# Transposes of stacked queries and keys placed singly between the products of the MLP, the second block of eight in a PSUM pair of its own

## The chip, the cores and the metric

The kernel runs on one core of one Trainium2 chip. The metric is the time of one execution in microseconds (us), as the device measures it, the median of several runs. Below, TensorE has two rows in the profile: PE for its matrix products and transposes, PEld for the loads of the stationary operand (128 columns of weights) that stand before each of them. VectorE is DVE, ScalarE is ACT, GpSimd is POOL.

## The reference

One block of a diffusion transformer over 8 sequences of 256 tokens and 288 features, 16 heads of 18, MLP width 1152, all in float32:

```python
def ln(z): return (z - mean(z)) * rsqrt(var(z) + 1e-6)          # over the last axis
sh_msa, sc_msa, g_msa, sh_mlp, sc_mlp, g_mlp = split(swish(c) @ w_mod + b_mod, 6)
...
q, k, v = heads((ln(x) * (1 + sc_msa) + sh_msa) @ w_qkv + b_qkv)
q, k = ln(q) * g_q, ln(k) * g_k                                  # per head, 18 features
o = softmax(q @ k.T * 18 ** -0.5) @ v
x = x + g_msa * (o @ w_proj + b_proj)
h = gelu_tanh((ln(x) * (1 + sc_mlp) + sh_mlp) @ w1 + b1)
return x + g_mlp * (h @ w2 + b2)
```

## The kernel before, in words

Each sequence is taken by a **pass** of a software pipeline. Every engine has its own instruction stream, written out by hand, and the streams are tied by counting semaphores. `passes` runs a body for p = 1, a hardware loop for p = 2 to 5, and a body for p = 6; sequences 0 and 7 have code of their own ahead and behind. In pass p TensorE does, in this order:

- the scores and weighted values of sequence p (`scores` L618, `values` L631), with the queries, keys and values of sequence p + 1 among them (`qkv`, recorded at L303 in `dense`),
- the back transposes of the attention output (`o_back`, L645 and L646) and its projection (`project`, L303),
- the MLP of sequence m = p - 1, in five units of two 128-wide tiles of the hidden layer (the fifth has one tile). `up(m, i)` makes unit i: seven products for each tile (`dense`, L303, 256 columns move). ACT then makes the GELU of it twice (L1032), DVE the low part (L1388), and `down(m, i)` multiplies it by the second weights: twelve products for a unit, 288 columns (L682). The two sums of `down` stay in PSUM banks 0 and 1 through all units,
- the **stack transposes** of sequence q = p + 1. Normalised queries and keys are split into a high and a low part and stacked in `qk_stack` (ACT L977, DVE L1319). `stack_transpose(q, n)` for block n = 0 to 3 makes eight transposes of 128 x 128 (L599): four of the queries, four of the keys. ACT and DVE copy them to `qT` and `kT` (`q_read` L989, `k_read` L1329, `last_q_read` L1335), which the next pass's scores read. All four blocks use PSUM bank 6 for queries and 7 for keys (`stack_bank`), so block n waits until block n - 1 has been read,
- the three layer-norm transposes for the next MLP (`ln_transpose(1, p, j)`, L567).

The part around the change is written in `mlp` and in its callback `behind`:

```python
for i in range(MU - 1):
    down(m, i)
    if i + 2 < MU:
        up(m, i + 2)
    behind(i)        # stack_transpose(p + 1, i); after block 2 also the ln_transposes
```

So a block of eight transposes stands after `up(m, 2)`, after `up(m, 3)`, after `up(m, 4)` and after `down(m, 3)`. The last unit, `down(m, 4)`, comes in the next pass behind its first scores. Blocks for sequences 0 and 1 are made before the passes start; the passes make the blocks of sequences 2 to 7, which is six passes with 32 stack transposes each. In the text "unit tile" is one 128-wide tile of a unit.

Of the kernel before, what the change touches and what calls it, by code (L numbers as in the profile page):

```python
# [33 lines left out]
P = 128  # L34
# [30 lines left out]
def dit_block(nc, x, condT, w_mod, b_mod, w_qkv, b_qkv, g_q, g_k, w_proj, b_proj, w1, b1, w2, b2,  # L65
# [4 lines left out]
    with ExitStack() as ctx:  # L70
# [156 lines left out]

        def stack_bank(q, n):

            return (6, 4, 2, 0)[n] if is_int(q, 0) else (0, 0, 3, 0)[n] if is_int(q, 1) else 6  # L230


        s_const = sem("constants_made")
# [58 lines left out]
            body(LAST - 1, False, True)  # L292


        def dense(pe, dst, hi, lo, tail, cols, act_moves):

            terms = [(hi(0), w_hi[:, 0, cols]), (hi(1), w_hi[:, 1, cols]),
                     (hi(0), w_lo[:, 0, cols]), (hi(1), w_lo[:, 1, cols]),
                     (lo(0), w_hi[:, 0, cols]), (lo(1), w_hi[:, 1, cols]),
                     (tail, w_tail[:, cols])]  # L300
            for n, (a, w) in enumerate(terms):
                lhsT, rhs = (w, a) if act_moves else (a, w)
                last = nc.tensor.matmul(dst, lhsT, rhs, start=(n == 0), stop=(n == len(terms) - 1))  # L303
            return last


# [198 lines left out]
        def _(pe):  # L505
# [73 lines left out]
                if parts[-1] == 1:  # L579
                    last.then_inc(s_qkv, 1)  # L580

            def stack_transpose(q, n):

                t, i = n // 2, n % 2
                pe.wait_ge(s_stack, q * TILES + t + 1)
                for c, s_done, read in ((0, s_stq, s_qT), (1, s_stk, s_kT)):
                    before = (3 + c) * q + n
                    if is_int(q, 0):
                        pe.wait_ge(s_mod, 2)
                        pe.wait_ge(s_v, TILES)  # L590
                        pe.wait_ge(s_qkn, TILES)
                    elif is_int(q, 1):
                        if n in (1, 3):
                            pe.wait_ge(read, before - (n == 3))
                    elif n > 0:
                        pe.wait_ge(read, before)
                    for k in range(4):
                        u = 4 * i + k
                        last = nc.tensor.transpose(  # L599
                            psum[:, stack_bank(q, n) + c, k * P:(k + 1) * P].bitcast(F32R),  # L600
                            qk_stack[:, t, c, 2 * u:2 * u + 2, :].rearrange("p h r -> p (h r)"), ident_r[:, :])
                    last.then_inc(s_done, 1)

            def scores(p, u):

# [49 lines left out]
            def unit_tiles(i):  # L655
                return range(2 * i, min(2 * i + 2, FT))

            def up_tile(m, f):
                i = f // 2
                if f % 2 == 0 and (i >= 2 or is_last(m)):  # L660
                    pe.wait_ge(s_gelu, MU * m + i - 1)
                last = dense(pe, psum[:, hidden_bank(m, i), (f % 2) * SEQ:(f % 2 + 1) * SEQ],
                             lambda k: xs_hi[1][:, k, :], lambda k: xs_lo[1][:, k, :], xs_tail[1][:, :],
                             slice(W_1 + f * P, W_1 + (f + 1) * P), True)
                if f % 2 or f == FT - 1:
                    last.then_inc(s_up, 1)

            def up(m, i):
                for f in unit_tiles(i):
                    up_tile(m, f)  # L670

            def down(m, i):
                pe.wait_ge(s_hs, MU * m + i + 1)
                slot = hidden_slot(m, i)
                for t in range(TILES):
                    dst = psum[:, down_bank(m, t), 0:H]
                    if i == 0:
                        nc.tensor.matmul(dst, ones_r[:, :], b2_rows[:, :], start=True, stop=False)
                    for f in unit_tiles(i):
                        tok = slice((f % 2) * SEQ + t * P, (f % 2) * SEQ + (t + 1) * P)  # L680
                        for n, (a, w) in enumerate(((hid_hi, w2_hi), (hid_hi, w2_lo), (hid_lo, w2_hi))):
                            last = nc.tensor.matmul(dst, a[:, slot, tok], w[:, f, :],  # L682
                                                    start=False, stop=(f == FT - 1 and n == 2))
                    if t == 0 and is_last(m) and i == MU - 1:
                        last.then_inc(s_down0, 1)
                last.then_inc(s_down, 1)

            def mlp(m, banks_read, between, behind):


                pe.wait_ge(s_xs[1], 3 * m + 3)
                up(m, 0)
                between()
                up(m, 1)
                pe.wait_ge(*banks_read)
                for i in range(MU - 1):
                    down(m, i)
                    if i + 2 < MU:
                        up(m, i + 2)
                    behind(i)  # L700


            def attn_transpose(p):
                pe.wait_ge(s_attn, GROUPS * p + GROUPS)
# [126 lines left out]
            def body(p, further, older):  # L831
                wait_for_scores(p)
                if older:
                    pe.wait_ge(s_xv[1], 3 * p)
                    pe.wait_ge(s_gelu, (p - 1) * MU)

                first_scores(p, older)
                pe.wait_ge(s_kT, 4 * p + 4)
                pe.wait_ge(s_qlast, p + 1)
                attention(p, older)  # L840
                qkv(p + 1, 1, (2, 0))
                o_back(p, 0)
                qkv(p + 1, 1, (1,))
                o_back(p, 1)

                def between():
                    project(p, 0)
                    project(p, 1)
                    pe.wait_ge(s_v, (p + 1) * TILES + TILES)

                def behind(i):

                    if i == 0:
                        pe.wait_ge(s_pg, (p + 1) * TILES)
                    stack_transpose(p + 1, i)
                    if i == 2:
                        pe.wait_ge(s_qkn, (p + 1) * TILES + TILES)
                        pe.wait_ge(s_v, (p + 1) * TILES + TILES)
                        pe.wait_ge(s_gelu, MU * (p - 1) + 4)
                        for j in range(3):  # L860
                            ln_transpose(1, p, j)

                if not older:
                    pe.wait_ge(s_w1, 1)
                    pe.wait_ge(s_w2, 1)
                pe.wait_ge(s_v, (p + 1) * TILES + 1)
                mlp(p - 1, (s_qkn, (p + 1) * TILES + 1), between, behind)

            passes(pe, body)

# [62 lines left out]
        def _(act):  # L933
# [191 lines left out]
            def body(p, further, older):  # L1125
                for u in range(UNITS):
                    exp(p, u)
                if is_int(p, 1):
                    for j in range(3):
                        modulate(1, 0, j)  # L1130
                qkv_read(p + 1, 0)
                o_read(p, 0)
                o_read(p, 1)
                qkv_read(p + 1, 1)
                load_table(ACT.Gelu_apprx_tanh)
                gelu(p - 1, 0)
                qk_high(p + 1, 0)
                gelu(p - 1, 1)
                gelu(p - 1, 2)
                q_read(p + 1, 0)  # L1140
                qk_high(p + 1, 1)
                gelu(p - 1, 3)
                q_read(p + 1, 1)
                gelu(p - 1, 4)
                q_read(p + 1, 2)
                for j in range(3):
                    modulate(1, p, j)
                load_table(ACT.Exp)
# [22 lines left out]
        def _(dve):  # L1171
# [406 lines left out]
            def body(p, further, older):  # L1578
# [59 lines left out]
                normalise(1, p, x2)  # L1638
                k_read(p + 1, 1)
                split_hidden(p - 1, 3)  # L1640
                split_hidden(p - 1, 4)
                k_read(p + 1, 2)
                if further:
                    dve.wait_ge(s_zT[1], 3 * (p + 1))
                    normalise(0, p + 2, x_ln)
# [67 lines left out]
```

## Time and profile before

| what | value |
|---|---|
| time of the runs, median (lowest, highest) | 347.45 us (347.44, 349.02) |
| profiled execution, own time | 347.06 us |
| its span, first to last instruction | 345.3 us |
| PE busy | 323.4 us, 94% of the span, 2806 instructions |
| PEld busy | 279.6 us, 81% |
| DVE, ACT, POOL busy | 266.2, 208.5, 64.0 us |
| all stack transposes, PE (L599) | 256, mean 254 ns of one |

A PE instruction's duration in these rows covers its whole way through the array (about 0.25 to 0.30 us), and instructions overlap; what one costs in a dense stretch is the distance between two starts. PEclk in the page is the granted clock of TensorE in tenths of full speed.

### The profile page before, as it was taken

The page shows a single profiled execution, that of the slowest core. Times are in us where ns is not written, and L with a number is a line of the kernel's source. Part 1 is how long each engine was busy: PE and PEld are TensorE (multiplying, and loading weights), DVE is VectorE, ACT ScalarE, POOL GpSimd, SP SyncE. Part 2 cuts the span into 40 slices and gives each one's busy share as a digit, 9 for nine tenths or more (in the row PEclk, how much of TensorE's full clock was granted, in tenths as well). Part 3 has the DMA queues.
Part 4 walks back from the last instruction along what each step waited for, and adds up shares of the span by engine and source line. Part 5 has one row for each costly group of instructions (what it writes and reads, how often), then busy time and mean ns, then how long its engine had stood idle before and what let it go on. Part 6 is the DMA issues. An engine that isn't in the chain of part 4 may idle for free.

```text
span 345.3 us, 8254 instructions
## 1 busy us (share of the span) xinstructions
PE 323.4 (94%) x2806; PEld 279.6 (81%) x2806; DVE 266.2 (77%) x751; ACT 208.5 (60%) x351; POOL 64.0 (19%) x155
## 2 busy tenths in 40 slices
PE   8986798768999999999999999999999999999995
PEld 7666357745899689977999699969996899779995
DVE  3988288798988888978897988888888887647343
ACT  1746375646376838594757656683769376974432
POOL 7002000100063004500270007100630053001000
PEclk9998889869999999999999999999999999999999
DMA  7991101100100310031002100030101001000010
GB/s 243 275 313 41 38 11 43 27 27 2 17 2 2 106 36 3 0 100 39 0 0 79 58 0 0 10 105 22 51 0 20 34 8 48 19 35 2 2 51 34
DMA packets 13163, 16.43 MB, mean 48 GB/s; under 512 B 1556, under 2 KB 11850, under 8 KB 13136
## 3 DMA queue, kind: packets, MB, share of 16 engines
q1 hardware_dynamic: 12830, 15.41, 15.4%
q10 hardware_dynamic: 306, 0.67, 0.7%
q8 instruction: 16, 0.26, 0.3%
q14 instruction: 11, 0.09, 0.1%
HBM read 13.69 MB, written 2.38 MB: 47 GB/s over the span
## 4 chain that ended last, share of the span: by engine, by line
PE 75%; DVE 12%; issue 5%; ACT 3%; DMA 2%; POOL 1%; DVEq 0%; SPq 0%; ACTq 0%
PE psum L303 29%; PE psum L682 16%; PE psum L631 9%; PE psum L618 6%; PE psum L599 6%; PE psum L567 3%; PE psum L515 2%; PE psum L707 2%; DMA x_ln<-in_x 2%; PE psum L645 1%; PE psum L541 1%; DVE w_lo L1453 1%; DVE arena L1392 1%; ACT qk_stack L977 1%; DVE qk_sum L1253 1%
## 5 line engine op out<-in xcount | busy, mean ns | idle before, releaser
L1007 ACT ACTIVATE arena<-psum 128x1024 f32<-128x1024 f32 x64 | 61.8, 1024 | 13.3 <-PE psum L618 13.0
L1032 ACT ACTIVATE arena<-psum 128x512 f32<-128x512 f32 (+1 forms) x40 | 22.1, 553 | 46.9 <-PE psum L303 45.4
L682 PE MATMUL psum<-w_hi,hid_hi 128*128 128x288 f32 x144 | 44.4, 308 | 0.0
L469 POOL TENSOR_TENSOR arena<-arena,gain 128x288 f32<-128x288 f32 x16 | 12.2, 761 | 172.8 <-DVE arena L1308 172.8
L682 PE MATMUL psum<-w_hi,hid_lo 128*128 128x288 f32 x144 | 42.4, 295 | 0.0
L682 PE MATMUL psum<-w_lo,hid_hi 128*128 128x288 f32 x144 | 42.4, 295 | 0.0
L1388 DVE TENSOR_TENSOR hid_lo<-arena,hid_hi 128x512 fp32r<-128x512 f32 (+1 forms) x40 | 25.8, 644 | 20.2 <-ACT hid_hi L1032 20.1
L631 PE MATMUL psum<-arena,v_ext 128*32 128x256 f32 x512 | 36.0, 401 | 0.0
L618 PEld LDWEIGHTS psum<-qT,kT 55*128 55x128 f32 x256 | 19.4, 194 | 17.5 <-issue 12.3
L618 PE MATMUL psum<-qT,kT 55*128 55x256 f32 x256 | 29.5, 332 | 4.2 <-issue 2.2
L599 PE MATMUL psum<-ident_r,qk_stack 128*128 128x128 f32 x256 | 27.0, 254 | 4.6 <-DVE qk_stack L1319 4.1
L599 PEld LDWEIGHTS psum<-ident_r,qk_stack 128*128 128x128 f32 x256 | 25.5, 145 | 5.4 <-issue 3.4
L303 PE MATMUL psum<-xs_hi_mlp,w_hi 128*128 128x256 f32 x144 | 29.7, 287 | 0.0
L956 ACT ACTIVATE arena<-psum 128x576 f32<-128x576 f32 x16 | 10.3, 651 | 32.0 <-PE psum L303 28.6
L303 PE MATMUL psum<-xs_lo_mlp,w_hi 128*128 128x256 f32 x144 | 28.9, 282 | 0.0
L303 PE MATMUL psum<-xs_hi_mlp,w_lo 128*128 128x256 f32 x144 | 28.6, 280 | 0.0
L682 PEld LDWEIGHTS psum<-w_hi,hid_hi 128*128 128x128 f32 x144 | 27.1, 188 | 0.8
L682 PEld LDWEIGHTS psum<-w_lo,hid_hi 128*128 128x128 f32 x144 | 27.1, 188 | 0.0
L682 PEld LDWEIGHTS psum<-w_hi,hid_lo 128*128 128x128 f32 x144 | 27.1, 188 | 0.0
L303 PEld LDWEIGHTS psum<-xs_hi_mlp,w_hi 128*128 128x128 f32 x144 | 22.5, 189 | 0.7 <-issue 0.4
L631 PEld LDWEIGHTS psum<-arena,v_ext 128*32 128x32 f32 x512 | 13.7, 112 | 10.8 <-issue 1.8
L1032 ACT ACTIVATE hid_hi<-psum 128x512 fp32r<-128x512 f32 (+1 forms) x40 | 22.0, 550 | 0.0
(159 smaller groups left out, 796.8 us busy)
## 6 DMA issues: line engine op xcount, KB each, us to landing
x_ln<-in_x SPq DMA_DIRECT2D x8, 288.0 KB, 2.9
arena<-in_x SPq DMA_DIRECT2D x8, 288.0 KB, 2.9
out<-arena SPq DMA_DIRECT2D x7, 288.0 KB, 2.2
arena<-in_w SPq DMA_DIRECT2D x1, 1296.0 KB
arena<-in_w SPq DMA_DIRECT2D x1, 1152.0 KB
arena<-gate_scratch SPq DMA_DIRECT2D x8, 144.0 KB, 3.5
gate<-gate_scratch SPq DMA_DIRECT2D x8, 144.0 KB, 3.0
arena<-in_w_qkv SPq DMA_DIRECT2D x2, 432.0 KB, 6.4
```

The costliest lines, as they stand in the source:

```text
L303: last = nc.tensor.matmul(dst, lhsT, rhs, start=(n == 0), stop=(n == len(terms) - 1))
L469: nc.gpsimd.tensor_tensor(q_gained[:, t, :].rearrange("p (h d) -> p h d", d=HD), qk_norm[:, t, 0:H].rearrange("p (h d) -> p h d", d=HD), g ...
L515: last = nc.tensor.matmul(dst, silu[0:rows, k, :], raw[0:rows, k, i * H:(i + 1) * H], start=(k == 0), stop=(k == 2))
L567: last = nc.tensor.transpose(psum[0:rows, bank, at + t * P:at + (t + 1) * P], z[:, t, j * P:j * P + rows], ident[:, :])
L599: last = nc.tensor.transpose(psum[:, stack_bank(q, n) + c, k * P:(k + 1) * P].bitcast(F32R), qk_stack[:, t, c, 2 * u:2 * u + 2, :].rearran ...
L618: last = nc.tensor.matmul(psum[:, two + j, kt * SEQ:(kt + 1) * SEQ], kT[rows, u, kt * P:(kt + 1) * P], qT[rows, u, :], start=True, stop=True)
L631: last = nc.tensor.matmul(psum[32 * c:32 * c + 32, 4 + g % 2, 0:SEQ], v_ext[:, kt, 4 * g + c, :], prob[:, u % 4, j * 2 * SEQ + kt * SEQ:j ...
L682: last = nc.tensor.matmul(dst, a[:, slot, tok], w[:, f, :], start=False, stop=(f == FT - 1 and n == 2))
L956: nc.scalar.activation(squares[:, t, :].rearrange("p (c n) -> p c n", c=2), psum[:, 3 * t:3 * t + 2, 0:H], ACT.Square).then_inc(s_sq, 1)
L1007: nc.scalar.activation(prob[:, u % 4, :].rearrange("p (c n) -> p c n", c=2), psum[:, score_bank(u):score_bank(u) + 2, :], ACT.Exp).then_in ...
L1032: last = nc.scalar.activation(dst[:, slot, 0:n], psum[:, hidden_bank(m, i), 0:n], ACT.Gelu_apprx_tanh)
L1388: nc.vector.tensor_tensor(hid_lo[:, slot, 0:n], hidden[:, slot, 0:n], hid_hi[:, slot, 0:n], ALU.subtract).then_inc(s_hs, 1)
```

## The change

The blocks are no longer eight transposes in a row. `stack_transpose` is cut into single steps (`stack_step`), and `dense` and `down` take a callback that is called behind each product. Block 0 goes into `up(m, 2)` and block 1 into `up(m, 3)`: one transpose behind the last product of the first unit tile, and one behind each of the seven products of the second. Block 2 goes into `down(m, 2)` and block 3 into `down(m, 3)`: one behind each of the last eight of twelve products. Block 1 gets PSUM banks 3 and 4 instead of 6 and 7; its wait for the reading of block 0 falls away, and instead it waits until the queries and keys in banks 3 and 4 have been normalised. The layer-norm transposes, which use banks 4, 5 and 3, now wait until block 1 has been read. ACT and DVE read block 2 before the GELU and the low part of unit 4, not behind them.

```diff
-            return (6, 4, 2, 0)[n] if is_int(q, 0) else (0, 0, 3, 0)[n] if is_int(q, 1) else 6
+            return (6, 4, 2, 0)[n] if is_int(q, 0) else (0, 0, 3, 0)[n] if is_int(q, 1) else (6, 3, 6, 6)[n]
...
-        def dense(pe, dst, hi, lo, tail, cols, act_moves):
+        def dense(pe, dst, hi, lo, tail, cols, act_moves, behind=None):
...
                 last = nc.tensor.matmul(dst, lhsT, rhs, start=(n == 0), stop=(n == len(terms) - 1))
+                if behind:
+                    behind(n)
...
-            def stack_transpose(q, n):
+            def stack_step(q, n, step):
+
+                t, i, c, k = n // 2, n % 2, step // 4, step % 4
+                s_done, read = ((s_stq, s_qT), (s_stk, s_kT))[c]
+                if step == 0:
+                    pe.wait_ge(s_stack, q * TILES + t + 1)
+                if k == 0:
...
-                    elif n > 0:
-                        pe.wait_ge(read, before)
+                    elif n == 1:
+                        pe.wait_ge(s_qkn, q * TILES + TILES)
+                    elif n >= 2:
+                        pe.wait_ge(read, before - (n == 2))
+                u = 4 * i + k
+                last = nc.tensor.transpose(
+                    psum[:, stack_bank(q, n) + c, k * P:(k + 1) * P].bitcast(F32R),
+                    qk_stack[:, t, c, 2 * u:2 * u + 2, :].rearrange("p h r -> p (h r)"), ident_r[:, :])
+                if k == 3:
                     last.then_inc(s_done, 1)
...
+            def up_with_stack(m, i, q, n):
+
+                up_tile(m, 2 * i, lambda step: stack_step(q, n, 0) if step == 6 else None)
+                up_tile(m, 2 * i + 1, lambda step: stack_step(q, n, step + 1))
...
+            def down_with_stack(m, i, q, n):
+                down(m, i, lambda step: stack_step(q, n, step - 4) if step >= 4 else None)
...
+                down(m, 0)
+                pe.wait_ge(s_pg, q * TILES)
+                up_with_stack(m, 2, q, 0)
+                down(m, 1)
+                up_with_stack(m, 3, q, 1)
+                down_with_stack(m, 2, q, 2)
+                up(m, 4)
+                pe.wait_ge(s_gelu, MU * m + 4)
+                pe.wait_ge(s_qT, 3 * q + 2)
+                pe.wait_ge(s_kT, 4 * q + 2)
+                for j in range(3):
+                    ln_transpose(1, p, j)
+                down_with_stack(m, 3, q, 3)
```

How PE's order moves at two places. First the end of `up(m, 2)` and the start of `down(m, 1)` in the body of p = 1; `xs_..._mlp` are the activations of the MLP, `hid_..` the hidden layer, L303 is `dense`. Before:

```order
L303 MATMUL psum<-xs_tail_mlp,w_tail 128x256
L303 MATMUL psum<-xs_hi_mlp,w_hi 128x256 x2
L303 MATMUL psum<-xs_hi_mlp,w_lo 128x256 x2
L303 MATMUL psum<-xs_lo_mlp,w_hi 128x256 x2
L303 MATMUL psum<-xs_tail_mlp,w_tail 128x256
L599 MATMUL psum<-ident_r,qk_stack 128x128 [waits qk_stack_ready,proj_gated]
L599 MATMUL psum<-ident_r,qk_stack 128x128 x7
L682 MATMUL psum<-w_hi,hid_hi 128x288 [waits hidden_split]
```

The same place of the change, where the transposes stand at L604 and the down products at L697:

```order
L303 MATMUL psum<-xs_tail_mlp,w_tail 128x256
L604 MATMUL psum<-ident_r,qk_stack 128x128 [waits qk_stack_ready]
L303 MATMUL psum<-xs_hi_mlp,w_hi 128x256
L604 MATMUL psum<-ident_r,qk_stack 128x128
L303 MATMUL psum<-xs_hi_mlp,w_hi 128x256
...
L303 MATMUL psum<-xs_tail_mlp,w_tail 128x256
L604 MATMUL psum<-ident_r,qk_stack 128x128
L697 MATMUL psum<-w_hi,hid_hi 128x288 [waits hidden_split]
```

Every one of the eight transposes now has a product before and behind it, where seven of the eight had a transpose behind them. Second, on PE too, from `up(m, 4)` to the middle of `down(m, 3)` before, where block 2 stands behind the one unit tile of `up(m, 4)` and block 3 (not shown) behind the last product of `down(m, 3)`:

```order
L303 MATMUL psum<-xs_tail_mlp,w_tail 128x256
L599 MATMUL psum<-ident_r,qk_stack 128x128 [waits qT_written,qk_stack_ready]
L599 MATMUL psum<-ident_r,qk_stack 128x128 x3
L599 MATMUL psum<-ident_r,qk_stack 128x128 [waits kT_written]
L599 MATMUL psum<-ident_r,qk_stack 128x128 x3
L567 MATMUL psum<-ident,z 128x128 [waits gelu_done,z_ready_mlp,v_read,qk_normalised]
```

And in the change, from the fifth product of `down(m, 2)` on:

```order
L697 MATMUL psum<-w_lo,hid_hi 128x288
L604 MATMUL psum<-ident_r,qk_stack 128x128 [waits qT_written,qk_stack_ready]
L697 MATMUL psum<-w_hi,hid_lo 128x288
...
L604 MATMUL psum<-ident_r,qk_stack 128x128
L303 MATMUL psum<-xs_hi_mlp,w_hi 128x256 [waits gelu_done]
...
L303 MATMUL psum<-xs_tail_mlp,w_tail 128x256
L569 MATMUL psum<-ident,z 128x128 [waits kT_written,z_ready_mlp,qT_written,gelu_done]
```

Block 2 has moved ahead of `up(m, 4)` by one unit tile and into `down(m, 2)`, and the layer-norm transposes now follow `up(m, 4)` directly.

## Rows read from the trace of the kernel before

**Rows 1.** The page: busy time of PE and PEld, granted clock in 40 slices.
```profile
PE 323.4 (94%) x2806; PEld 279.6 (81%) x2806; DVE 266.2 (77%) x751; ACT 208.5 (60%) x351; POOL 64.0 (19%) x155
...
PEclk9998889869999999999999999999999999999999
```

**Rows 2.** Windows, one pass: length, busy PE, PEld, DVE, ACT, POOL, clock, DMA share, GB/s.
```profile
150.30:186.80 36.50, 36.27 (x336) 32.21 (x335) 31.11 (x91) 24.07 (x41) 8.47 (x20) 1.00 0.11 32
```

**Rows 3.** PE's waits, 113 to 296 us, then the chain that ended last, 174 to 188 us.
```profile
PE psum L618 <- DVE arena L1392: 0.9, 4, 0.3
by line: PE psum L682 44.0%; PE psum L303 29.7%; PE psum L599 18.2%; PE psum L567 4.9%; PE psum L618 4.8%
```

**Rows 4.** Timeline, PE, block 0 of one pass: start, us, engine, line, operation, count.
```profile
174.38 0.39 PE L303 MATMUL psum<-xs_hi_mlp,w_hi 128*128 128x256 f32 x2
174.62 0.40 PE L303 MATMUL psum<-xs_hi_mlp,w_lo 128*128 128x256 f32 x2
175.92 0.28 PE L303 MATMUL psum<-xs_tail_mlp,w_tail 98*128 98x256 f32 x1
176.05 0.80 PE L599 MATMUL psum<-ident_r,qk_stack 128*128 128x128 f32 x8
176.68 0.37 PE L682 MATMUL psum<-w_hi,hid_hi 128*128 128x288 f32 x1
```

**Rows 5.** Timeline, PEld, the same place.
```profile
176.65 0.19 PEld L682 LDWEIGHTS psum<-w_hi,hid_hi 128*128 128x128 f32 x1
176.76 0.19 PEld L682 LDWEIGHTS psum<-w_lo,hid_hi 128*128 128x128 f32 x1
176.89 0.19 PEld L682 LDWEIGHTS psum<-w_hi,hid_lo 128*128 128x128 f32 x1
```

**Rows 6.** Timeline, PE and PEld, blocks 1, 2 and 3 of the same pass.
```profile
180.02 0.80 PE L599 MATMUL psum<-ident_r,qk_stack 128*128 128x128 f32 x8
180.73 0.19 PEld L682 LDWEIGHTS psum<-w_lo,hid_hi 128*128 128x128 f32 x1
183.15 0.79 PE L599 MATMUL psum<-ident_r,qk_stack 128*128 128x128 f32 x8
184.46 0.19 PEld L682 LDWEIGHTS psum<-w_lo,hid_hi 128*128 128x128 f32 x1
185.92 0.30 PE L682 MATMUL psum<-w_hi,hid_lo 128*128 128x288 f32 x1
186.05 0.80 PE L599 MATMUL psum<-ident_r,qk_stack 128*128 128x128 f32 x8
```

**Rows 7.** Other transposes with a product behind: groups, timeline PE, timeline PEld.
```profile
L707 PE MATMUL psum<-ident,arena 128*128 128x128 f32 x56 | 7.3, 273 | 0.4 <-DVE arena L1346 0.4
161.73 1.04 PE L707 MATMUL psum<-ident,arena 128*128 128x128 f32 x8
162.49 0.30 PEld L303 LDWEIGHTS psum<-w_hi,xs_hi_qkv 128*128 128x128 f32 x2
```

**Rows 8.** Timeline, PE, first three of a block; then the line L599, 130 to 180 us.
```profile
139.40 0.38 PE L599 MATMUL psum<-ident_r,qk_stack 128*128 128x128 f32 x3
L599 PE MATMUL psum<-ident_r,qk_stack x40: 222/248/283, 139.4 to 176.6; 128*128 128x128 f32 x40
```

**Rows 9.** Timeline, PE, block 1 of the first two passes.
```profile
106.44 0.46 PE L599 MATMUL psum<-ident_r,qk_stack 128*128 128x128 f32 x4
107.11 0.54 PE L599 MATMUL psum<-ident_r,qk_stack 128*128 128x128 f32 x4 [0.21 <-DVE kT L1329]
143.37 0.94 PE L599 MATMUL psum<-ident_r,qk_stack 128*128 128x128 f32 x8
```

**Rows 10.** Timeline, DVE and ACT, what the moved transposes wait for and what follows.
```profile
173.94 0.94 DVE L1319 TENSOR_TENSOR qk_stack<-arena,qk_stack 128x288 fp32r<-128x288 f32 x2
179.97 0.81 DVE L1319 TENSOR_TENSOR qk_stack<-arena,qk_stack 128x288 fp32r<-128x288 f32 x2
187.52 1.94 ACT L1007 ACTIVATE arena<-psum 128x1024 f32<-128x1024 f32 x2 [0.17 <-PE psum L618]
```

More of the change, by code:

```diff
@@ L580, in qkv @@
                     last.then_inc(s_qkv, 1)
-            def stack_transpose(q, n):
-                t, i = n // 2, n % 2
-                pe.wait_ge(s_stack, q * TILES + t + 1)
-                for c, s_done, read in ((0, s_stq, s_qT), (1, s_stk, s_kT)):
+            def stack_step(q, n, step):
[4 more added lines that the diff above has]
+                if k == 0:
                     before = (3 + c) * q + n
@@ L594, in stack_transpose @@
                             pe.wait_ge(read, before - (n == 3))
-                    elif n > 0:
-                        pe.wait_ge(read, before)
[L597 to L601, printed above, removed]
+                    elif n == 1:
[7 more added lines that the diff above has]
+                if k == 3:
                     last.then_inc(s_done, 1)
+            def stack_transpose(q, n):
+                for step in range(8):
+                    stack_step(q, n, step)
             def scores(p, u):
@@ L656, in unit_tiles, with up_tile @@
                 return range(2 * i, min(2 * i + 2, FT))
-            def up_tile(m, f):
+            def up_tile(m, f, behind=None):
                 i = f // 2
@@ L663, in up_tile @@
                              lambda k: xs_hi[1][:, k, :], lambda k: xs_lo[1][:, k, :], xs_tail[1][:, :],
-                             slice(W_1 + f * P, W_1 + (f + 1) * P), True)
+                             slice(W_1 + f * P, W_1 + (f + 1) * P), True, behind)
                 if f % 2 or f == FT - 1:
@@ L670, in up, with down @@
                     up_tile(m, f)
-            def down(m, i):
+            def up_with_stack(m, i, q, n):
+                up_tile(m, 2 * i, lambda step: stack_step(q, n, 0) if step == 6 else None)
+                up_tile(m, 2 * i + 1, lambda step: stack_step(q, n, step + 1))
+            def down(m, i, behind=None):
                 pe.wait_ge(s_hs, MU * m + i + 1)
@@ L683, in down @@
                                                     start=False, stop=(f == FT - 1 and n == 2))
+                            if behind:
+                                behind(6 * t + 3 * (f % 2) + n)
                     if t == 0 and is_last(m) and i == MU - 1:
@@ L686, in down @@
                 last.then_inc(s_down, 1)
[L688 to L700, printed above, removed]
+            def down_with_stack(m, i, q, n):
+                down(m, i, lambda step: stack_step(q, n, step - 4) if step >= 4 else None)
             def attn_transpose(p):
@@ L844, in body @@
                 o_back(p, 1)
[L846 to L861, printed above, removed]
                 if not older:
@@ L865, in body @@
                     pe.wait_ge(s_w2, 1)
-                pe.wait_ge(s_v, (p + 1) * TILES + 1)
-                mlp(p - 1, (s_qkn, (p + 1) * TILES + 1), between, behind)
+                m, q = p - 1, p + 1
+                pe.wait_ge(s_v, q * TILES + 1)
+                pe.wait_ge(s_xs[1], 3 * m + 3)
+                up(m, 0)
+                project(p, 0)
+                project(p, 1)
+                pe.wait_ge(s_v, q * TILES + TILES)
+                up(m, 1)
+                pe.wait_ge(s_qkn, q * TILES + 1)
+                down(m, 0)
[11 more added lines that the diff above has]
+                down_with_stack(m, 3, q, 3)
             passes(pe, body)
@@ L1143, in body @@
                 q_read(p + 1, 1)
+                q_read(p + 1, 2)
                 gelu(p - 1, 4)
-                q_read(p + 1, 2)
                 for j in range(3):
@@ L1640, in body @@
                 split_hidden(p - 1, 3)
+                k_read(p + 1, 2)
                 split_hidden(p - 1, 4)
-                k_read(p + 1, 2)
                 if further:
```

## The prediction

> **What bounds the kernel now.** The page comes first: PE is busy for 94% of the span, and its granted clock is full, 2.4 GHz, in every slice but five, all in the first quarter [rows 1]. Next the windows, cut by pass: from the second pass on a pass takes 36.5 us, PE is busy in 36.27 of them, DVE in 31 and ACT in 24 [rows 2]. Then the waits of PE and the chain that ended last: over five passes PE waits only 0.9 us in all, and around the change the chain is PE's own instructions, one behind the other [rows 3]. So TensorE's own pace sets the time there, and what the change is worth is the price of a stack transpose in a dense stretch: in a row with others before, single among products after. This is read from starts in the timeline, PE and PEld side by side.
>
> **How the rows read.** Products of an MLP unit tile start 0.12 us apart (two pairs, 174.38 and 174.62) [rows 4], those of `down` 0.13 us (176.76 to 176.89) [rows 5]. In a dense stretch the load for the next product starts when a product starts, never a second one ahead. The first product behind a block has a row from 176.68 that is 0.37 us long, where one in a stream has about 0.29, so its real start is 0.08 later, at 176.76; that is also where the next load begins [rows 4, 5]. Its own load began at 176.65. So a product's load takes 0.11 us until the product can start. Among products this hides behind 0.12 or 0.13 us of streaming; behind a transpose, with only 128 columns to move, it does not.
>
> **Price before, one pass.** Block 0: from its first transpose at 176.05 to the real start of the product at 176.76, 0.71 us for eight [rows 4, 5]. Block 1: 180.02 to 180.73, 0.71 [rows 6]. Block 2 has six layer-norm transposes behind it: 183.15 to 184.46, 1.31 us [rows 6]. Plain float32 transposes of this shape cost 0.11 each: eight L707 span 1.04, less one duration of 0.27, over seven distances [rows 7]. So 1.31 less 6 x 0.11 is 0.65 for block 2. Block 3: the eighth starts at 186.05 + 0.80 - 0.25 = 186.60 (0.25 is the median duration) [rows 6, 8]. That makes 0.55 for seven; the eighth is followed by the next pass's scores before and after, so it is left out of both sums. In all 2.62 us for 31 transposes, 0.085 each.
>
> **Price after.** From product to transpose nothing is gained or lost: 175.92 to 176.05 and 185.92 to 186.05 are 0.13 us, what a product would have taken [rows 4, 6]. The transpose's load hides behind the product. But the load of the product behind it can start only with the transpose itself, and takes 0.11. Two places show this step. Behind block 0 it is 176.65 to 176.76 [rows 5]. Behind L707 the last transpose starts at 161.73 + 1.04 - 0.27 = 162.50, the product's load at 162.49, and the next load, hence the product, at 162.49 + 0.30 - 0.19 = 162.60: 0.11 [rows 7]. No row shows one stack transpose alone between two products, so this is bounded. Below: behind a product the second and third transpose follow after (0.38 - 0.25) / 2 = 0.065 us [rows 8], as if the product's load were as short as theirs. Above: 0.115 by the digits of the rows, and 0.01 if each change from product to transpose costs what 0.13 in place of 0.12 would mean [rows 4]: 0.125. I take 0.112, because a product's load, wherever its length can be seen, took 0.11. Then 31 x 0.112 = 3.47 us, 0.85 more per pass, and 6 x 0.85 = 5.1 us over the six passes. The bounds are 31 x 0.065 = 2.0 (six passes: -3.6) and 31 x 0.125 = 3.9 (+7.5).
>
> The Trainium skill, TensorE: Matmul & The Clock Gate, section Back-to-back issue gap, speaks against this: in a stream of load and product pairs it gives a sustained 81 ns per product at 128 columns, wherever the pair stands. By that figure, as an estimate, 31 x 0.081 = 2.5 us, 0.1 less per pass. The trace agrees with it inside a block (0.085) and not for L707 (0.11).
>
> **The bank pair.** Block 1 no longer waits for the reading of block 0. In the first pass the fourth transpose starts at 106.44 + 0.46 - 0.25 = 106.65 and the fifth at 107.11: 0.46 where 0.085 is normal, 0.38 lost. In the second pass the block's row is 0.94 long, in later ones 0.80: 0.14 lost [rows 6, 9]. In the other four passes nothing is lost. So the banks give back 0.52 us in all.
>
> **What moves earlier.** Block 0 starts one unit tile earlier, at about 175.21 (halfway from 174.38 to 176.05). The second low part it needs ends at 173.94 + 0.94 = 174.88, 0.33 earlier [rows 4, 10]. Block 2 starts one unit tile and several products earlier. With block 0 inside, `down(m, 1)` starts at 176.05 + 0.90 = 176.95. Then come 3.26 us (176.76 to 180.02), block 1 with 0.90, and five products of 0.13: 181.76. The low parts for block 2 end at 179.97 + 0.81 = 180.78, 0.98 earlier; ACT, which feeds them, may be pushed back by the 0.90 of block 0, still within that [rows 6, 10]. I cost both at nothing. If this cover is gone, PE stands in `down(m, 2)`, and everything behind waits. ACT and DVE only exchange two reads with work on unit 4. Of the exponentials that follow, the row says that ACT stood idle for 0.17 us until the scores came [rows 10], so ACT is ready when PE is, if only just; reading block 2 before the last GELU takes one read off its path between that GELU and the exponentials, and moving blocks 2 and 3 shortens PE's path there as well.
>
> **The sum.** +5.1 - 0.5 = +4.6 us. The profiled execution took 347.06 us (span 345.3 and 1.76 around it), so 351.7; the runs' median is 347.45, which would give 352.05. I forecast 351.9, slower by 1.3%. What a measurement here can tell from no change is about 0.5%, 1.7 us.
>
> **Rivals.**
> - *The load is hidden after all.* PE brings the product's load in ahead, and a single transpose costs only its own 0.065 us. For it: transposes behind a product do follow this fast [rows 8]. Against: no row shows a product's load in under 0.11, nor one that starts before the instruction ahead has started [rows 5, 7]. Price: -3.6 - 0.5, so 343.0, faster. It decides as soon as the real start of a product lies less than about 0.085 us behind its transpose.
> - *A flat price.* A transpose costs its 0.085 us anywhere, because what limits it is its own load. Price: 31 x 0.085 = 2.64, no change per pass; only the 0.5 us of the banks is won, 346.6. Against: its load is hidden behind the product ahead, and the next load is another's.
> - *A late input on top.* Block 2 or the first exponentials start too early or too late by some 0.3 us in every pass, 6 x 0.3 = 1.8 us on top: 353.5. For it: block 0 has 0.33 to spare [rows 10]. Against: block 2 has 0.98 before ACT's delay, and PE's own delay gives DVE time.
>
> **How the numbers follow.** Dearer single transposes, without new waits, 0.70; with new waits 0.07; the flat price 0.10; the hidden load 0.13. The first has a range of its own: 0.105 to 0.12 per transpose is +3.8 to +6.6 before the banks, 350.4 to 353.2. The range 346.5 to 353.9 leaves out the hidden load and the ends of the others, not quite 2 in 10. Faster by over 0.5% (under 345.7) is the hidden load, 0.13; within it the flat price, 0.10; slower (over 349.2) the rest, 0.77.
>
> **What would show it.** In the changed trace, starts in the second unit tile of `up(m, 2)` should alternate: 0.12 from product to transpose, 0.11 back, and the load of each such product should begin with the transpose. A pass should take 36.5 + 0.85 = 37.35 us with no new wait. The gap in block 1 of the first pass should be gone. The prediction is wrong if a product follows its transpose in 0.085 or less, if PE's wait list names DVE L1319 or the exponentials of ACT for some 0.3 us per pass, or if the granted clock falls below full speed after the first quarter, which would make all distances twice as long.

## The result and the profile after

The changed kernel takes **352.93 us** (median of 4 runs, 351.93 to 353.94), the kernel before 348.24 us beside it (347.44 to 349.23): a ratio of 1.0133, 95% interval [1.0082, 1.0185]. It is slower, by 4.7 us.

The page of the profiled run (353.81 us) answers to [rows 1]:

```profile
span 352.0 us, 8254 instructions
PE 328.9 (93%) x2806; PEld 284.0 (81%) x2806; DVE 266.9 (76%) x751; ACT 208.6 (59%) x351; POOL 64.1 (18%) x155
PEclk9998869869999999999999999999999999999999
L604 PE MATMUL psum<-ident_r,qk_stack 128*128 128x128 f32 x256 | 49.4, 234 | 4.6 <-DVE qk_stack L1327 4.2
```

As many instructions as before, the same two counts on PE and PEld, full clock after the first quarter: nothing was added, and the time is longer. One pass in the windows of the changed kernel (first score of p = 3 to first score of p = 4) answers to [rows 2]:

```profile
153.50:190.90 37.40, 37.17 (x335) 33.05 (x333) 31.25 (x90) 24.18 (x41) 8.48 (x20) 1.00 0.11 32
```

PE is still busy in all but 0.23 us of the pass, at full clock. Its waits over five passes (116 to 302 us) answer to [rows 3]:

```profile
PE psum L628 <- DVE arena L1400: 0.9, 4, 0.2
```

It is the same single wait, with the same 0.9 us. So the longer pass holds no new wait; PE's own instructions take longer. PE's timeline in the second unit tile of `up(m, 2)`, the place of [rows 4]:

```profile
178.16 0.40 PE L303 MATMUL psum<-xs_lo_mlp,w_hi 128*128 128x256 f32 x2
178.40 0.28 PE L303 MATMUL psum<-xs_tail_mlp,w_tail 98*128 98x256 f32 x1
178.52 0.22 PE L604 MATMUL psum<-ident_r,qk_stack 128*128 128x128 f32 x1
178.58 0.33 PE L303 MATMUL psum<-xs_hi_mlp,w_hi 128*128 128x256 f32 x1
178.75 0.22 PE L604 MATMUL psum<-ident_r,qk_stack 128*128 128x128 f32 x1
178.81 0.34 PE L303 MATMUL psum<-xs_hi_mlp,w_hi 128*128 128x256 f32 x1
```

And PEld at the same place, which answers to [rows 5]:

```profile
178.42 0.14 PEld L604 LDWEIGHTS psum<-ident_r,qk_stack 128*128 128x128 f32 x1
178.52 0.19 PEld L303 LDWEIGHTS psum<-xs_hi_mlp,w_hi 128*128 128x128 f32 x1
178.66 0.14 PEld L604 LDWEIGHTS psum<-ident_r,qk_stack 128*128 128x128 f32 x1
```

Read the two together. A transpose starts every 0.23 us, where products alone start every 0.12: 0.11 more for each transpose. A product's row stands 0.06 behind its transpose's, but it is 0.33 us long instead of 0.28, so its real start is 0.05 to 0.06 later, at about 178.64; the next load begins at 178.66 and agrees. The product's load begins at 178.52, with the transpose, and the product starts 0.11 to 0.12 later, when that load has come in. The transpose itself would have been through in about 0.065 [rows 8]. The rest is PE standing still behind a load, and the profile counts it as busy.

The passes can be measured by their first scores. PE's timeline has them for p = 1 and for p = 7, before and then after:

```profile
71.46 0.62 PE L618 MATMUL psum<-qT,kT 55*128 55x256 f32 x6 [0.29 <-DVE kT L1329]
...
296.08 0.51 PE L618 MATMUL psum<-qT,kT 55*128 55x256 f32 x4
```

```profile
73.72 0.58 PE L628 MATMUL psum<-qT,kT 55*128 55x256 f32 x2 [0.29 <-DVE kT L1337]
...
302.82 0.50 PE L628 MATMUL psum<-qT,kT 55*128 55x256 f32 x4
```

The six passes take 224.62 us before and 229.10 after, 4.48 more. A little of the first pass is decided ahead of the change: its back transposes start 20.29 us behind its first score before and 20.14 after, where the order of work is still the same.

```profile
91.75 0.51 PE L645 MATMUL psum<-ident_r,o_split 128*128 128x128 f32 x4 [0.42 <-DVE arena L1354]
```

```profile
93.86 0.51 PE L655 MATMUL psum<-ident_r,o_split 128*128 128x128 f32 x4 [0.42 <-DVE arena L1362]
```

Without these 0.15 us the six passes are 4.63 longer. The spans of the two profiled runs differ by 6.7; 2.26 of that lies ahead of p = 1, where the order of work is the same in both. The windows of that stretch, before and then after, show a lower granted clock (column after POOL: 0.93, then 0.91):

```profile
0.00:71.40 71.40, 58.53 (x420) 44.96 (x420) 51.51 (x150) 39.18 (x67) 11.43 (x33) 0.93 0.43 123
```

```profile
0.00:73.70 73.70, 59.07 (x420) 44.39 (x420) 51.64 (x150) 39.17 (x67) 11.45 (x33) 0.91 0.43 119
```

Runs of one and the same kernel differ by some 2 us, and this stretch can account for that: the change's two runs with a mean granted clock of 0.975 and 0.976 took 351.93 and 352.05 us, those with 0.971 and 0.964 took 353.81 and 353.94. The middle passes (p = 3 to 5) of one run repeat within 0.06 us. So the experiments below are read by the pass first, and by the timed runs second.

### The profile page after: what moved, and what is told of

Its sections match the earlier page's. It is cut to its first block, busy times and chain, and to the rows that moved or that the text cites. A ratio compares the mean times of both kernels' runs of the same rounds, so it can differ in the third digit from the quotient of the medians.

```text
span 352.0 us, 8254 instructions
## 1 busy us (share of the span) xinstructions
PE 328.9 (93%) x2806; PEld 284.0 (81%) x2806; DVE 266.9 (76%) x751; ACT 208.6 (59%) x351; POOL 64.1 (18%) x155
## 4 chain that ended last, share of the span: by engine, by line
PE 80%; DVE 10%; issue 4%; ACT 3%; DMA 2%; DVEq 0%; SPq 0%; ACTq 0%
PE psum L303 33%; PE psum L697 18%; PE psum L641 9%; PE psum L628 6%; PE psum L604 5%; PE psum L569 3%; PE psum L517 2%; DMA x_ln<-in_x 2%; PE psum L712 2%; PE psum L655 1%; DVE w_lo L1461 1%; PE psum L543 1%; DVE arena L1400 1%; ACT qk_stack L985 1%; PE psum L693 1%
## 5 line engine op out<-in xcount | busy, mean ns | idle before, releaser
L604 PE MATMUL psum<-ident_r,qk_stack 128*128 128x128 f32 x256 | 49.4, 234 | 4.6 <-DVE qk_stack L1327 4.2
L697 PE MATMUL psum<-w_hi,hid_hi 128*128 128x288 f32 x144 | 45.6, 316 | 0.0
L697 PE MATMUL psum<-w_hi,hid_lo 128*128 128x288 f32 x144 | 44.3, 307 | 0.0
L697 PE MATMUL psum<-w_lo,hid_hi 128*128 128x288 f32 x144 | 43.7, 304 | 0.0
L604 PEld LDWEIGHTS psum<-ident_r,qk_stack 128*128 128x128 f32 x256 | 33.3, 143 | 5.1 <-issue 3.5
L641 PE MATMUL psum<-arena,v_ext 128*32 128x256 f32 x512 | 36.8, 408 | 0.2 <-ACT arena L1015 0.2
L303 PE MATMUL psum<-xs_hi_mlp,w_hi 128*128 128x256 f32 x144 | 31.9, 298 | 0.0
L303 PE MATMUL psum<-xs_lo_mlp,w_hi 128*128 128x256 f32 x144 | 30.9, 291 | 0.0
L303 PE MATMUL psum<-xs_hi_mlp,w_lo 128*128 128x256 f32 x144 | 30.8, 290 | 0.0
L697 PEld LDWEIGHTS psum<-w_hi,hid_hi 128*128 128x128 f32 x144 | 27.1, 188 | 0.8
L697 PEld LDWEIGHTS psum<-w_lo,hid_hi 128*128 128x128 f32 x144 | 27.1, 189 | 0.0
L697 PEld LDWEIGHTS psum<-w_hi,hid_lo 128*128 128x128 f32 x144 | 27.0, 188 | 0.0
L1337 DVE CAST kT<-psum 128x512 fp32r<-128x512 f32 x30 | 20.6, 687 | 5.1 <-PE psum L604 5.1
L303 PEld LDWEIGHTS psum<-xs_hi_mlp,w_hi 128*128 128x128 f32 x144 | 23.2, 189 | 0.7 <-issue 0.4
```

The lines of the kernel that those rows point to most:

```text
L604: last = nc.tensor.transpose(psum[:, stack_bank(q, n) + c, k * P:(k + 1) * P].bitcast(F32R), qk_stack[:, t, c, 2 * u:2 * u + 2, :].rearran ...
L641: last = nc.tensor.matmul(psum[32 * c:32 * c + 32, 4 + g % 2, 0:SEQ], v_ext[:, kt, 4 * g + c, :], prob[:, u % 4, j * 2 * SEQ + kt * SEQ:j ...
L697: last = nc.tensor.matmul(dst, a[:, slot, tok], w[:, f, :], start=False, stop=(f == FT - 1 and n == 2))
L1337: nc.vector.tensor_copy(kT[:, 4 * i:4 * i + 4, t * P:(t + 1) * P], psum[:, stack_bank(q, n) + 1, :].rearrange("p (u n) -> p u n", u=4)).th ...
```

## The experiments

Three theories of the 0.11 us: **A**, the exposed load (the next product's load starts only with the transpose, takes 0.11, and 128 moving columns do not cover it); **B**, a fixed price for each change between a transpose and a product; **C**, a single transpose is slow by itself. The pass below is always the one from p = 4 to p = 5, the difference of two start times of first scores; before it is 36.52 us, after 37.38:

```profile
186.78 0.50 PE L618 MATMUL psum<-qT,kT 55*128 55x256 f32 x4
...
223.30 0.50 PE L618 MATMUL psum<-qT,kT 55*128 55x256 f32 x4
```

```profile
190.94 0.61 PE L628 MATMUL psum<-qT,kT 55*128 55x256 f32 x6
...
228.32 0.61 PE L628 MATMUL psum<-qT,kT 55*128 55x256 f32 x6
```

| kernel | pass, us | median, us | before beside it | ratio [95%] |
|---|---|---|---|---|
| the change | 37.38 | 352.93 | 348.24 | 1.0133 [1.0082, 1.0185] |
| bank pair alone | 36.52 | 347.22 | 347.52 | 0.9982 [0.9952, 1.0012] |
| change, 96 weight columns | 36.67 | 348.34 | 347.46 | 1.0014 [0.9984, 1.0043] |
| change, 64 weight columns | 35.99 | 344.39 | 347.46 | 0.9910 [0.9880, 0.9941] |
| change, plain products | 37.37 | 356.81 | 347.46 | 1.0258 [1.0185, 1.0331] |
| blocks, plain products | 37.32 | 354.76 | 347.46 | 1.0199 [1.0064, 1.0334] |
| change, in pairs | 36.87 | 349.30 | 347.52 | 1.0054 [1.0023, 1.0086] |
| change, 256 moving columns | 37.59 | 352.91 | 347.52 | 1.0144 [1.0080, 1.0207] |
| blocks, block 2 woven | 36.39 | 346.97 | 347.52 | 0.9984 [0.9952, 1.0016] |

The rows of plain products and of 256 moving columns rest on two runs each.

### The bank pair alone

The kernel before, with blocks of eight where they were, and block 1 in banks 3 and 4:

```diff
-            return (6, 4, 2, 0)[n] if is_int(q, 0) else (0, 0, 3, 0)[n] if is_int(q, 1) else 6
+            return (6, 4, 2, 0)[n] if is_int(q, 0) else (0, 0, 3, 0)[n] if is_int(q, 1) else (6, 3, 6, 6)[n]
...
-                    elif n > 0:
-                        pe.wait_ge(read, before)
+                    elif n == 1:
+                        pe.wait_ge(s_qkn, q * TILES + TILES)
+                    elif n >= 2:
+                        pe.wait_ge(read, before - (n == 2))
...
+                        pe.wait_ge(s_qT, 3 * (p + 1) + 2)
+                        pe.wait_ge(s_kT, 4 * (p + 1) + 2)
                         for j in range(3):
                             ln_transpose(1, p, j)
```

> The kernel before with block 1 in banks 3 and 4 and with the waits that belong to it, the blocks of eight left as they were. Both theories: the 0.38 us and the 0.14 us that block 1 of the first two passes lost are won, later passes stay at 36.52 us; 0.5 us in all, 0.15%, ratio 0.9985. A rival: the layer-norm transposes, which now wait until block 1 is read, lose it again; then the ratio is 1.000 and PE's wait list names that read.

Block 1 of the first pass, in PE's timeline of this kernel, which answers to [rows 9]:

```profile
108.05 0.80 PE L601 MATMUL psum<-ident_r,qk_stack 128*128 128x128 f32 x8
```

Where there were two rows with a wait of 0.21 us between them, there is one row of normal length. The first pass takes 41.57 us (42.14 before), the second 36.55 (36.66), the later ones 36.52 as before. The trace shows 0.68 us won in two passes, but 0.16 of it lies ahead of block 1: here too the back transposes of the first pass start 20.13 us behind its first score (20.29 before). That leaves 0.52 for the banks. The waits that the layer-norm transposes got cost nothing: PE's wait list names no place that the kernel before does not have. The interval of the timed runs holds both this gain and nothing. The rest of the change, which is above all the single transposes, thus carries the whole loss.

### Fewer weight columns behind each transpose

If the load is what PE stands behind, a shorter load must give the time back. In the changed kernel, 28 products of a pass that follow a stack transpose load only 96, or only 64, of their 128 columns (the diff is that with 64; `narrow` is set for the second unit tile):

```diff
+                to = dst
+                if narrow:
+                    lhsT, to = lhsT[:, 0:64], dst[0:64, :]
-                last = nc.tensor.matmul(dst, lhsT, rhs, start=(n == 0), stop=(n == len(terms) - 1))
+                last = nc.tensor.matmul(to, lhsT, rhs, start=(n == 0), stop=(n == len(terms) - 1))
...
+                            rows = 64 if behind and 6 * t + 3 * (f % 2) + n >= 5 else P
-                            last = nc.tensor.matmul(dst, a[:, slot, tok], w[:, f, :],
+                            last = nc.tensor.matmul(dst[0:rows, :], a[:, slot, tok.start:tok.start + rows], w[:, f, :],
```

> The changed kernel, but the 28 products per pass that stand behind a transpose within their unit load only 96 of their 128 weight columns (the last 32 rows of those results are left out). Theory A, exposed load: what stands between a transpose and the product behind it is that product's load, 0.108 us for 128 columns, in proportion to the columns. With 96 it is 0.081 + 0.003, so a pass (37.38 us in the changed kernel) shortens by 28 x 0.029 = 0.8 to 36.57 us. Theory B, a fixed price for each change between transposing and multiplying: 37.38 us. Theory C, a single transpose takes 0.11 us by itself: 37.38 us.

> The same with 64 of 128 weight columns (half of the rows of those results left out). A: the load would be 0.054 us, less than the 0.065 that the transpose itself takes, so transpose to product falls to 0.065 and a pass to 37.38 - 28 x 0.048 = 36.04 us. B and C: 37.38 us. If a load of 64 columns costs something of its own that 128 does not, the pass is longer than A says and the starts will show where.

PE's timeline with 64 columns, and the pass of that kernel:

```profile
176.35 0.22 PE L607 MATMUL psum<-ident_r,qk_stack 128*128 128x128 f32 x1
176.41 0.28 PE L306 MATMUL psum<-xs_hi_mlp,w_hi 128*64 128x256 f32 x1
176.53 0.22 PE L607 MATMUL psum<-ident_r,qk_stack 128*128 128x128 f32 x1
...
187.33 0.62 PE L631 MATMUL psum<-qT,kT 55*128 55x256 f32 x6
...
223.32 0.62 PE L631 MATMUL psum<-qT,kT 55*128 55x256 f32 x6
```

The product's row has its normal 0.28 us again, so it starts where its row starts, 0.06 behind the transpose, and the pair takes 0.18 instead of 0.23. With 96 columns the pair takes 0.205, from four pairs, and the product follows in 0.09 (a row 0.06 behind, and 0.03 longer):

```profile
178.72 0.22 PE L607 MATMUL psum<-ident_r,qk_stack 128*128 128x128 f32 x1
178.78 0.31 PE L306 MATMUL psum<-xs_hi_mlp,w_hi 128*96 128x256 f32 x1
...
179.54 0.22 PE L607 MATMUL psum<-ident_r,qk_stack 128*128 128x128 f32 x1
```

The passes took 36.67 (A: 36.57) and 35.99 (A: 36.04), in either case within 0.1 of what the exposed load gives. The load itself is shorter by 0.02 to 0.03 us for each 32 columns left out, in PEld's rows with 96 and then with 64 columns (0.19 us with 128):

```profile
178.72 0.16 PEld L306 LDWEIGHTS psum<-xs_hi_mlp,w_hi 128*96 128x96 f32 x1
```

```profile
176.53 0.13 PEld L306 LDWEIGHTS psum<-xs_hi_mlp,w_hi 128*64 128x64 f32 x1
```

The number of changes from one kind to the other, the transposes, and the 256 columns that move are as they were. A narrower load also makes a result of fewer rows, but the product itself does not stream faster for it: from product to transpose it is still 0.12 us (176.41 to 176.53). Only the way from transpose to product is shorter, and neither B nor C has a reason for that.

### Ordinary products in place of transposes

Each stack transpose of the changed kernel as a product with the identity, singly; and the same in the kernel before, where the blocks of eight stay (with the bank pair):

```diff
-                last = nc.tensor.transpose(
-                    psum[:, stack_bank(q, n) + c, k * P:(k + 1) * P].bitcast(F32R),
-                    qk_stack[:, t, c, 2 * u:2 * u + 2, :].rearrange("p h r -> p (h r)"), ident_r[:, :])
+                last = nc.tensor.matmul(
+                    psum[:, stack_bank(q, n) + c, k * P:(k + 1) * P],
+                    qk_stack[:, t, c, 2 * u:2 * u + 2, :].rearrange("p h r -> p (h r)"), ident_r[:, :],
+                    start=True, stop=True)
```

> The changed kernel with each stack transpose made as an ordinary product with the identity, so that TensorE never changes its kind of work there. A: its own load grows to 0.108 us but stays hidden behind the product ahead (0.12 or 0.13 us), and the load behind it is the same: pass 37.4 us, time unchanged. B: the 32 changes are gone, 32 x 0.026 = 0.83 us less, pass 36.55 us. C: no theory of its own, a shorter pass if the transpose mode is what takes long.

> The kernel before, with block 1 in banks 3 and 4 and each stack transpose made as an ordinary product with the identity, in blocks of eight as before. A: inside a block every load is now 0.108 us and stands behind only 128 columns, so each of the eight costs 0.112 instead of 0.085: pass 36.52 + 0.85 = 37.37 us, as long as with single transposes. B: there is no change of kind left, pass 36.4 us or less. C: 36.5 us.

Singly, the pass stays where it was, 37.37, though there is no change of kind left; PE's timeline has its two first scores:

```profile
193.82 0.51 PE L629 MATMUL psum<-qT,kT 55*128 55x256 f32 x4
...
231.19 0.51 PE L629 MATMUL psum<-qT,kT 55*128 55x256 f32 x4
```

In blocks, it grows to 37.32. The block in PE's timeline of the second kernel answers to [rows 4]:

```profile
178.94 1.01 PE L601 MATMUL psum<-ident_r,qk_stack 128*128 128x128 f32 x8
179.78 0.35 PE L685 MATMUL psum<-w_hi,hid_hi 128*128 128x288 f32 x1
```

And PEld, the eight loads and the second one behind them:

```profile
178.82 0.98 PEld L601 LDWEIGHTS psum<-ident_r,qk_stack 128*128 128x128 f32 x8
...
179.84 0.19 PEld L685 LDWEIGHTS psum<-w_lo,hid_hi 128*128 128x128 f32 x1
```

From the start of the block to the real start of the product behind it (179.78 + 0.35 - 0.29 = 179.84, where the next load begins) it is 0.90 us, 0.112 for each, where eight transposes took 0.71. Their loads follow each other at the same distance, (0.98 - 0.19) / 7 = 0.113. So the block was never cheap for being a block: by these rows it is cheap because the load ahead of a transpose is shorter (0.14 us) than that ahead of an ordinary product (0.19), from the same tile and of the same 128 columns. B falls.

The 3.9 us by which the first of these two exceeds the change's median is not in the passes: its first score of p = 1 comes at 77.09, 3.4 us later than with the change. Its two runs agree, and whether ordinary products are dearer in the prologue or only the clock was lower there I did not separate.

### In pairs, behind every second product

```diff
-                up_tile(m, 2 * i, lambda step: stack_step(q, n, 0) if step == 6 else None)
-                up_tile(m, 2 * i + 1, lambda step: stack_step(q, n, step + 1))
+                def pair(step):
+                    stack_step(q, n, step)
+                    stack_step(q, n, step + 1)
+                up_tile(m, 2 * i)
+                up_tile(m, 2 * i + 1, lambda step: pair(step - step % 2) if step in (0, 2, 4, 6) else None)
...
-                down(m, i, lambda step: stack_step(q, n, step - 4) if step >= 4 else None)
...
+                down(m, i, lambda step: pair(step - 5) if step in (5, 7, 9, 11) else None)
```

> The changed kernel with the transposes in pairs: two behind every second product. A: in a pair the second load keeps the loader for 0.087 us, then the product's load takes 0.108, so a pair costs 0.198 us where two singles cost 0.226: 16 x 0.028 = 0.45 us less, pass 36.93 us. B: half of the changes fall away, 16 x 0.026 = 0.42 us, the same within reach of the measurement. C: 0.065 or 0.085 for the second one, 36.5 to 36.8 us. This run does not part A from B; it gives the price by size of group.

The pass takes 36.87, so a little more than half of the loss is gone: half as many products stand behind a transpose. A pair in PE's timeline:

```profile
178.44 0.28 PE L303 MATMUL psum<-xs_hi_mlp,w_hi 128*128 128x256 f32 x1
178.56 0.29 PE L604 MATMUL psum<-ident_r,qk_stack 128*128 128x128 f32 x2
178.69 0.35 PE L303 MATMUL psum<-xs_hi_mlp,w_hi 128*128 128x256 f32 x1
```

From 178.56 to the real start of the product (178.69 + 0.35 - 0.28) it takes 0.20 us, where two singles take 0.22 and two of a block 0.17: only one exposed load in two. A gives that, and so would B; the run prices the rule, and does not part the two.

### Twice the moving columns

Stack transposes of sequences 2 to 7 with 256 columns of the first weights in place of the identity, so that 256 columns move instead of 128:

```diff
-                last = nc.tensor.transpose(
-                    psum[:, stack_bank(q, n) + c, k * P:(k + 1) * P].bitcast(F32R),
-                    qk_stack[:, t, c, 2 * u:2 * u + 2, :].rearrange("p h r -> p (h r)"), ident_r[:, :])
+                if not is_int(q, 0) and not is_int(q, 1):
+                    last = nc.tensor.matmul(
+                        psum[:, stack_bank(q, n) + c, k // 2 * 2 * P:(k // 2 + 1) * 2 * P],
+                        qk_stack[:, t, c, 2 * u:2 * u + 2, :].rearrange("p h r -> p (h r)"), w_hi[:, 0, 0:2 * P],
+                        start=True, stop=True)
+                else:
...
```

> The changed kernel with each stack transpose of sequences 2 to 7 made as an ordinary product that moves 256 columns (of w_hi) in place of 128, so that queries and keys are not transposed and the result is another. A: twice the columns take 0.119 us, the load behind them 0.111, so the load just hides and the extra 128 columns (0.053 us) cost only 0.007 each: pass 37.6 us. B and C: the columns come on top, 32 x 0.053 = 1.7 us, pass 39.1 us.

```profile
177.05 0.28 PE L303 MATMUL psum<-xs_hi_mlp,w_hi 128*128 128x256 f32 x1
177.16 0.28 PE L605 MATMUL psum<-w_hi,qk_stack 128*128 128x256 f32 x1
177.28 0.28 PE L303 MATMUL psum<-xs_hi_mlp,w_hi 128*128 128x256 f32 x1
177.39 0.28 PE L605 MATMUL psum<-w_hi,qk_stack 128*128 128x256 f32 x1
```

That is PE's timeline of this kernel. A pair takes 0.23, as with 128 columns, and the pass 37.59, 0.21 longer than with the change and 1.5 below what was forecast by B or C. That forecast gave B too much, because these are ordinary products and no change of kind is left; with 0.83 off for that, B gives 38.25, still 0.66 above what was measured. Twice the work in the instruction that stands between two products costs almost nothing, because PE stood there anyway until the next load was in.

### Where single transposes do pay

If a load is what a neighbour must cover, two short ones should suit each other. The plain float32 transposes of the layer norm (0.11 each, [rows 7]) have room. Blocks as before, the bank pair, and block 2 woven between the six of them:

```diff
             for t in range(TILES):
+                if ahead:
+                    ahead(2 * j + t)
                 last = nc.tensor.transpose(psum[0:rows, bank, at + t * P:at + (t + 1) * P],
                                               z[:, t, j * P:j * P + rows], ident[:, :])
...
-                    stack_transpose(p + 1, i)
+                    if i != 2:
+                        stack_transpose(p + 1, i)
...
+                        pe.wait_ge(s_qT, 3 * (p + 1) + 2)
+                        pe.wait_ge(s_kT, 4 * (p + 1) + 2)
                         for j in range(3):
-                            ln_transpose(1, p, j)
+                            ln_transpose(1, p, j, lambda n: stack_transpose(p + 1, 2, range(0, 3) if n == 0 else range(n + 2, n + 3)))
```

> e1_banks with block 2 woven into the six layer-norm transposes behind it: three transposes of the block, then one layer-norm transpose and one of the block in turn. A: the plain float32 transposes take 0.109 us each, long enough to hide the load of a stack transpose, and their own load is short, so six of the block cost 0.065 instead of 0.085 us: 0.12 us per pass, 0.7 us in all, with the banks 1.2 us, ratio 0.9965. B: a transpose behind a transpose is no change of kind: no difference to e1_banks, 0.9985.

```profile
184.68 0.30 PE L608 MATMUL psum<-ident_r,qk_stack 128*128 128x128 f32 x1
184.82 0.28 PE L569 MATMUL psum<-ident,z 128*128 128x128 f32 x1
184.85 0.31 PE L608 MATMUL psum<-ident_r,qk_stack 128*128 128x128 f32 x1
185.00 0.27 PE L569 MATMUL psum<-ident,z 128*128 128x128 f32 x1
185.03 0.30 PE L608 MATMUL psum<-ident_r,qk_stack 128*128 128x128 f32 x1
187.91 0.62 PE L628 MATMUL psum<-qT,kT 55*128 55x256 f32 x6
...
224.30 0.50 PE L628 MATMUL psum<-qT,kT 55*128 55x256 f32 x4
```

A pair takes 0.175 us, 0.065 more than the plain transpose alone, where a stack transpose in a block costs 0.085. The pass is 36.39, 0.13 below before, as A says. The first pass loses most of it again: block 2 now stands behind the wait of the layer-norm transposes for the reading of block 1, and there PE waits 0.63 us that the kernel with the bank pair alone does not:

```profile
111.56 0.42 PE L608 MATMUL psum<-ident_r,qk_stack 128*128 128x128 f32 x3 [0.63 <-DVE kT L1343]
```

That pass takes 42.30, where the bank pair alone takes 41.57, and all six take 224.03 against 224.62 before: 0.59 less, no more than with the bank pair alone (223.94). The timed runs give a ratio whose interval includes 1. So a faster pass is shown from the second on, and a faster kernel is not.

## Why the prediction was right, step by step

- **TensorE sets the pace, and no wait takes its place.** Right: from the second pass on the only wait is the one of [rows 3], unchanged, and the first pass has lost one, that in block 1, and got no new one. The late input, with its 0.33 us to spare, did not come.
- **A block costs 0.085 for each, a single one 0.112.** Right: with 31 of them, the passes from p = 3 on grew by 0.86 us, 0.028 each, against 0.85 forecast, and starts give 0.11 to 0.12. That the cause is the product's load, and not the mix of kinds, is shown by the narrow loads above all, then by ordinary products and the doubled columns. So the mechanism was right, and not the number alone: the rows show the product's load starting with the transpose, as forecast.
- **The flat price.** Refuted. The Trainium skill, TensorE: Matmul & The Clock Gate, section Back-to-back issue gap, gives 81 ns at 128 columns in a stream of load and product pairs; that it holds wherever the pair stands was the prediction's reading, for the section says nothing of neighbours of another width. Here the same 128 columns took 0.085 in a block, 0.11 between wide products, 0.112 as ordinary products in a block, and 0.065 between plain transposes. The same page of the Trainium skill, section LDWEIGHTS (loading the stationary operand), fits better: by its formula, as an estimate, a load of 128 columns takes 107 ns, and the product's load behind a transpose took 0.11 to 0.12.
- **The hidden load.** It fell: no product's load began ahead of the transpose before it, in the rows shown or elsewhere between 116 and 300 us. Its condition (a product within 0.085 us of its transpose) came only where the load was cut to 64 columns, and there the pass did fall below that of before.
- **The bank pair gives back 0.52 us.** Right: by itself it gave 0.57 and 0.11, 0.68 in all, and 0.52 without the 0.16 that lies ahead of block 1. Within the change the first pass grew by 0.30 and the second by 0.74, where 0.47 and 0.71 follow from the forecast. The second fits, and so does the first from its back transposes on: 0.15 of the missing 0.17 was won ahead of them. Why that part of the pass was shorter is not shown; a stretch of low clock falls into it, in either run.
- **The sum.** +4.6 forecast, +4.48 measured in the six passes (+4.63 without what lies ahead of the change), +4.7 between medians. The forecast of 351.9 lies 1.0 below the median: 0.8 of it is the kernel before, which beside the change had a median of 348.24 instead of 347.45.

Not tried: putting blocks 2 and 3 among the products of the next pass.

## What to carry to other kernels

Before an instruction is put between two others, ask what hides the load of the one behind it: here a transpose of 128 columns between two products of 256 or 288 saved nothing, and exposed the load of the second. A busy engine can be standing still; the sign is a row that is longer than its equals, and a load that begins only with the instruction ahead. Instructions with a short load of their own belong together, or beside others that leave room; ordinary products of 128 columns gained nothing from standing in a block (0.112 us each, as singly). Check what a new order waits for in the first pass as well as in the later ones, as the woven block shows. And where runs differ by more than the gain, measure a pass, not the whole.

## What the runs showed of the hardware that was not expected

- The load ahead of a stack transpose is shorter than that of an ordinary product of the same tile and width: rows of 0.14 against 0.19 us, and a pace of 0.085 against 0.112 in blocks of eight. What makes it short stays open.
- Between two products, 256 moving columns cost nearly as much as 128 (0.23 us a pair in both; by the pass 0.007 us more for each, as theory A had forecast).
- Up to the first score of p = 1, the same work took 71.5 and 73.7 us with the granted clock at 0.93 and 0.91 (in pairs 70.6 at 0.95, with 96 weight columns 75.1 at 0.89, where that stretch has the same order too), while passes 3 to 5 of one run repeated within 0.06 us.
